# Bias of the last layer on VectorE, a new order of the last normalizations, SyncE as sender of the results, and four small moves in a one-core encoder and attention kernel

### What does this kernel compute?

```python
B, IN, HID, D, N, OUT, H = 512, 256, 256, 512, 4, 512, 8
sr, si = enc(er_...), enc(ei_...)     # gelu(layernorm(x @ W1.T + b1)) @ W2.T + b2, as [B, N, D]
qr, qi, kr, ki, vr, vi = heads(s @ W.T + b)                      # of sr and si, 8 heads of 64
ar = qr.kr + qi.ki ;  ai = qi.kr - qr.ki                         # per head, N x N
w = softmax(sqrt(ar ** 2 + ai ** 2 + 1e-08) * HD ** -0.5)
attn_r, attn_i = (w @ vr) @ Wo_r.T + bo_r, (w @ vi) @ Wo_i.T + bo_i
R = attn_r @ int_Wr - attn_i @ int_Wi ;  I = attn_r @ int_Wi + attn_i @ int_Wr
f = cos(arctan2(Ii * Rj - Ri * Ij, Ri * Rj + Ii * Ij)) * strength
sup_r, sup_i = sum_ij(f * R_j), sum_ij(f * I_j), both divided by
norm = sqrt(sum(sup_r ** 2 + sup_i ** 2) + 1e-08)
mr = sup_r @ meas_Mr.T - sup_i @ meas_Mi.T ;  mi = sup_r @ meas_Mi.T + sup_i @ meas_Mr.T
amp = sqrt(mr ** 2 + mi ** 2)
out = gelu(layernorm(amp @ post_W.T + post_b) * post_g + post_be)     # [512, 512]
```

### What was edited?

The diff has these parts. (1) `post`: the matmul with the diagonal of norms and the ScalarE activations that made the diagonals go; VectorE instead multiplies the product by 1/norm and adds the bias from PSUM into SBUF (`pos`), and works on from there. (2) The order of the last steps: `square(3)` stands ahead of `pos(0)`, `amp(3)` ahead of `norml(0)`, and the GELUs come later, in pairs. (3) SyncE issues the four result stores, not ScalarE. (4) `turn_back(c - 1)` stands after the last queries, not before them. (5) VectorE takes the last query tile from PSUM in two halves, and the scores of the first half wait for the first of them only. (6) The fourth transposition of the encoder stands after `Mv(1, 0)`. (7) The last pair of sum stores, `added_up(9)`, comes four weight loads later in SyncE's program. (8) A VectorE copy (`spread(1, 1)`) stands one step later.

```diff
@@ -72,7 +72,7 @@
...
-    steps = [("enc",), ("Mv", 0, 0), ("Mv", 0, 1), ("zv",), ("encT",), ("Mv", 1, 0), ("Mv", 1, 1), ("V", 0)]
+    steps = [("enc",), ("Mv", 0, 0), ("Mv", 0, 1), ("zv",), ("encT", 0, 1, 2), ("Mv", 1, 0), ("encT", 3), ("Mv", 1, 1), ("V", 0)]
     for n in (2, 3):
@@ -80,15 +80,14 @@
...
     for c in range(C):
-        if c:
-            steps += [("score", c - 1)]
         steps += [("qk", c, 0, 0), ("qk", c, 0, 1)]
...
             steps += [("turn", c - 1)]
-        steps += [("qk", c, 1, 0)]
+        steps += [("qk", c, 1, 0), ("qk", c, 1, 1)]
         if c:
             steps += [("turn_back", c - 1)]
-        steps += [("qk", c, 1, 1)]
+        if c < C - 1:
+            steps += [("score", c)]
     steps += [("score", C - 1), ("mix", 0), ("turn", C - 1), ("mix", 1), ("turn_back", C - 1), ("mix", 2), ("mix", 3)]
@@ -133,10 +132,10 @@
...
               ("meas", 2), ("evac", 2), ("super", u + 1), ("supT", u + 1), ("form", last, 0), ("form", last, 1), ("square", 0), ("square", 1), ("amp", 0), ("combine", 2),
-              ("amp", 1), ("square", 2), ("meas", last), ("moments", u + 1), ("norm", last), *(("diag", b) for b in range(BT)), ("amp", 2)]
-    steps += [("evac", last), ("post", 0), ("pos", 0), ("square", last), ("post", 1), ("norml", 0), ("amp", last), ("pos", 1), ("out", 0), ("post", 2),
-              ("norml", 1), ("pos", 2), ("norml", 2)]
-    return steps + [("post", last), ("out", 1), ("out", 2), ("pos", last), ("norml", last), ("out", last)]
+              ("amp", 1), ("square", 2), ("meas", last), ("moments", u + 1), ("norm", last), ("amp", 2)]
+    steps += [("evac", last), ("post", 0), ("square", last), ("pos", 0), ("post", 1), ("amp", last), ("norml", 0), ("pos", 1), ("norml", 1), ("post", 2),
+              ("pos", 2), ("out", 0), ("out", 1)]
+    return steps + [("post", last), ("pos", last), ("norml", 2), ("out", 2), ("norml", last), ("out", last)]
@@ -154,7 +153,7 @@
...
     if s == "encT":
-        return [(("encT", b), "gelu_ready", 4) for b in range(BT)]
+        return [(("encT", b), "gelu_ready", 4) for b in a]
     if s == "Mv":
@@ -169,7 +168,7 @@
...
         c, t, part = a
-        return [(("qk", c, t, n, e), "qk_by_dve" if e else "qk_by_act", 1 if e else 1 + t)
+        return [(("qk", c, t, n, e), "qk_by_dve" if e else "qk_by_act", 1 + ((t, n) == (1, N - 1)) if e else 1 + t)
                 for n in (2 * part, 2 * part + 1) for e in range(2)]
@@ -193,7 +192,7 @@
...
     if s == "post":
-        return [(("post", *a), "post_m", 1)]
+        return [(("post", *a), "post_sum", 1)]
     return []
@@ -287,7 +286,7 @@
...
         two = sb("two", [P, 1])
-        small = sb("small", [P, 88])
+        small = sb("small", [P, 84])
         rnorm = sb("rnorm", [P, BT])
@@ -350,8 +349,6 @@
...
         prow = R3[:, 6144:7680].rearrange("p (j f) -> p j f", j=3)
-
-        nd = R3[:, 7680:8192].rearrange("p (u b) -> p u b", u=BT)
         Ms = [ring[:, 2048 * j:2048 * (j + 1)].rearrange("p (k o) -> p k o", k=KD) for j in (0, 1, 2)]
@@ -600,7 +597,7 @@
...
                     to_add(9)
-                if n == WSLOTS + 5:
+                if n == WSLOTS + 9:
                     added_up(9)
@@ -620,6 +617,10 @@
...
             sp.dma_start(prow, rows[0:1, 512:2048].rearrange("o (j f) -> o j f", j=3).to_broadcast([P, 3, 512])).then_inc(sem("in_post"), 16)
+            for bt in range(BT):
+                sp.wait_ge(sem("gelu_out"), bt + 1)
+                sp.dma_start(out[bt * P:(bt + 1) * P, :], X[bt][:, 1536:2048]).then_inc(sem("outs"), 16)
+            sp.wait_ge(sem("outs"), 16 * BT)
@@ -658,7 +659,7 @@
...
                 if s == "encT":
-                    for b in range(BT):
+                    for b in a:
                         key = ("encT", b)
@@ -750,8 +751,12 @@
...
                     pe.wait_ge(sem("qk_by_act"), by_act - 1)
-                    read_of(pe, ("qk", c, 1, N - 1, 1))
+                    by_dve = emptied[number[("qk", c, 1, N - 1, 1)]][1]
+                    pe.wait_ge(sem("qk_by_dve"), by_dve - 1)
                     for gq in range(GQ):
+                        if gq == GQ // 2:
+
+                            pe.wait_ge(sem("qk_by_dve"), by_dve)
                         for x in range(2):
@@ -864,11 +869,8 @@
...
                     for k in range(KD):
-                        pe.matmul(bank(key), X[bt][:, 1024 + k * P:1024 + (k + 1) * P], Wp[:, k, :], start=k == 0, stop=False)
-
-                    pe.wait_ge(sem("in_post"), 16)
-                    pe.wait_ge(sem("diag_norm"), bt + 1)
-                    pe.matmul(bank(key), nd[:, bt], prow[:, 0], start=False, stop=True).then_inc(sem("tile_full"), 1)
+                        mm = pe.matmul(bank(key), X[bt][:, 1024 + k * P:1024 + (k + 1) * P], Wp[:, k, :], start=k == 0, stop=k == KD - 1)
+                    mm.then_inc(sem("tile_full"), 1)
@@ -924,9 +926,10 @@
...
                         act.activation(hT[:, 0, :, :, b * P:(b + 1) * P], gl[:, b, :].rearrange("p (e k b) -> p e k b", e=2, k=KH), ACT.Copy).then_inc(sem("h_hi_ready"), 1)
-                    act.wait_ge(sem("h_ready"), BT)
-                    act.wait_ge(sem("z_out1"), 16)
-                    act.dma_start(vb[:, 1], zd[1:2].to_broadcast([P, N, 512])).then_inc(sem("in_vb1"), 16)
+                    if BT - 1 in a:
+                        act.wait_ge(sem("h_ready"), BT)
+                        act.wait_ge(sem("z_out1"), 16)
+                        act.dma_start(vb[:, 1], zd[1:2].to_broadcast([P, N, 512])).then_inc(sem("in_vb1"), 16)
                 if s == "Mv" and a not in MV_DVE:
@@ -1099,13 +1102,6 @@
...
                     act.activation(small[:, 4 + bt:5 + bt], small[:, bt:bt + 1], ACT.Abs_reciprocal_sqrt).then_inc(sem("norm_a"), 1)
-                if s == "diag":
-                    (bt,) = a
-                    if bt == 0:
-
-                        full(act, ("attn", BT - 1, KD - 1, 1))
-                    act.wait_ge(sem("norm_ready"), bt + 1)
-                    act.activation(nd[:, bt], idn[:], ACT.Copy, scale=small[:, 84 + bt:85 + bt]).then_inc(sem("diag_norm"), 1)
                 if s == "square":
@@ -1121,9 +1117,6 @@
...
                     act.activation(X[bt][:, 1536:2048], X[bt][:, 512:1024], ACT.Gelu).then_inc(sem("gelu_out"), 1)
-                    act.wait_ge(sem("gelu_out"), bt + 1)
-                    act.dma_start(out[bt * P:(bt + 1) * P, :], X[bt][:, 1536:2048]).then_inc(sem("outs"), 16)
-            act.wait_ge(sem("outs"), 16 * BT)
@@ -1283,10 +1276,13 @@
...
                         dst = (QQ[:, 1, :] if t else KK[:, 1, :]).rearrange("p (s n b) -> p s n b", n=N, b=TB)[:, :, n, :]
-                        dve.tensor_scalar(dst, bank(key).rearrange("p (s b) -> p s b", b=TB), zc[:, t, 1, c, n:n + 1], None, ALU.add).then_inc(sem("qk_by_dve"), 1)
+                        src = bank(key).rearrange("p (s b) -> p s b", b=TB)
+
+                        for half in (slice(0, 16), slice(16, 32)) if (t, n) == (1, N - 1) else (slice(0, 32),):
+                            dve.tensor_scalar(dst[:, half], src[:, half], zc[:, t, 1, c, n:n + 1], None, ALU.add).then_inc(sem("qk_by_dve"), 1)
                     if st in sums_at:
                         add_up(sums_at[st])
-                    if (c, t, part) == (C - 2, 1, 1):
+                    if (c, t, part) == (C - 1, 0, 0):
                         spread(1, 1)
@@ -1468,7 +1464,6 @@
...
                     step(refine(rnorm[:, bt:bt + 1], x, y_, "norm_v", t), "norm_v")
-                    dve.tensor_tensor(small[:, 84 + bt:85 + bt], x, rnorm[:, bt:bt + 1], ALU.mult).then_inc(sem("norm_ready"), 1)
                 if s == "square":
@@ -1486,16 +1481,19 @@
...
                 if s == "pos":
-
                     (bt,) = a
+                    pos = X[bt][:, 0:512]
+                    dve.wait_ge(sem("in_post"), 16)
                     full(dve, ("post", bt))
+                    dve.scalar_tensor_tensor(pos, bank(("post", bt)), rnorm[:, bt:bt + 1], prow[:, 0], ALU.mult, ALU.add).then_inc(sem("post_sum"), 1)
+                    dve.wait_ge(sem("post_sum"), bt + 1)
                     st_, ag = small[:, 32 + 6 * bt:38 + 6 * bt], small[:, 12 + 2 * bt:14 + 2 * bt]
-                    step(dve.bn_stats(st_, bank(("post", bt))), "post_s")
+                    step(dve.bn_stats(st_, pos), "post_s")
                     step(dve.bn_aggr(ag, st_), "post_s")
-                    dve.scalar_tensor_tensor(small[:, 24 + bt:25 + bt], small[:, bt:bt + 1], EPS, ag[:, 1:2], ALU.mult, ALU.add).then_inc(sem("var_post"), 1)
+                    dve.tensor_scalar(small[:, 24 + bt:25 + bt], ag[:, 1:2], EPS, None, ALU.add).then_inc(sem("var_post"), 1)
                 if s == "norml":
                     (bt,) = a
-                    pos, pon = bank(("post", bt)), X[bt][:, 512:1024]
+                    pos, pon = X[bt][:, 0:512], X[bt][:, 512:1024]
```

### Where does the old version spend its time?

How to read it: one execution, slowest core, us unless ns; L and a number is a source line. 1 busy time by engine, 2 the same in 40 slices (tenths; PEclk the granted TensorE clock), 3 DMA queues, 4 the chain that set the end, 5 groups by cost and what they waited for, 6 DMA issues and landing times.

```text
span 695.3 us, 10503 instructions
## 1 busy us (share of the span) xinstructions
PE 667.4 (96%) x4424; PEld 560.4 (81%) x4424; DVE 441.5 (64%) x614; ACT 264.4 (38%) x369; POOL 137.5 (20%) x94
## 2 busy tenths in 40 slices
PE   7899999999999999999899989999999999999994
PEld 6588887887887878778888878888888888899861
DVE  4963343454113374756680469986999899699876
ACT  3551020211225465554652242534244363323435
POOL 1532031123216858554320000000000000000000
PEclk9999999999999999999999999999999999999998
DMA  7456326572013218692125992096018304880001
GB/s 273 161 221 225 122 121 234 206 267 81 1 63 120 62 67 210 147 218 90 57 76 235 265 377 84 17 342 246 0 54 304 127 1 133 304 335 1 1 1 61
DMA packets 20991, 102.70 MB, mean 148 GB/s; under 512 B 2496, under 2 KB 2752, under 8 KB 14032
## 3 DMA queue, kind: packets, MB, share of 16 engines
q1 hardware_dynamic: 17472, 89.95, 38.3%
q10 hardware_dynamic: 3472, 12.08, 4.4%
HBM read 79.98 MB, written 22.04 MB: 147 GB/s over the span
## 4 chain that ended last, share of the span: by engine, by line
PE 81%; DVE 8%; POOL 4%; ACT 2%; issue 2%; DMA 1%; SPq 0%; ACTq 0%; DVEq 0%
PE bank L634 46%; PE bank L827 24%; PE bank L850 6%; PE bank L765 3%; POOL sq L1541 2%; POOL sq L1538 2%; DVE R L1208 1%; DMA ring<-in_wv 1%; DVE R L1351 1%; DVE R L1170 1%; DVE R_split L1355 1%; PE bank L711 1%; DVE R L1286 0%; PE bank L859 0%; PE bank L867 0%
## 5 line engine op out<-in xcount | busy, mean ns | idle before, releaser
L634 PE MATMUL bank<-R_split 128*128 128x512 f32 x1136 | 273.2, 392 | 1.3 <-DVE R_split L1355 1.0
L634 PEld LDWEIGHTS bank<-R_split 128*128 128x128 f32 x1136 | 213.4, 189 | 48.4 <-issue 2.8
L827 PE MATMUL bank<-R 128*128 128x256 f32 x768 | 168.7, 382 | 2.4 <-issue 2.4
L827 PEld LDWEIGHTS bank<-R 128*128 128x128 f32 x768 | 146.5, 192 | 22.8 <-issue 2.8
L634 PE MATMUL bank<-R_split,ring_split 128*128 128x512 f32 x400 | 103.3, 392 | 0.0
L634 PEld LDWEIGHTS bank<-R_split,ring_split 128*128 128x128 f32 x400 | 74.9, 188 | 15.8 <-issue 0.2
L1518 POOL TENSOR_TENSOR R_split<-ring,R_split 128x1024 fp32r<-128x1024 f32 x17 | 43.5, 2585 | 121.0 <-ACT R_split L897 106.7
L1271 DVE COPY R<-bank 128x512 f32<-128x512 f32 x16 | 11.1, 692 | 62.0 <-PE bank L634 59.7
L850 PE MATMUL bank<-R,ring 128*128 128x128 f32 x384 | 43.4, 275 | 0.8 <-ACT R L1097 0.8
L850 PEld LDWEIGHTS bank<-R,ring 128*128 128x128 f32 x384 | 43.2, 192 | 1.1 <-issue 1.0
L953 ACT ACTIVATE R<-bank 128x512 f32<-128x512 f32 x16 | 9.6, 598 | 79.2 <-PE bank L634 73.1
(11 more groups left out here) (147 smaller groups left out, 751.6 us busy)
## 6 DMA issues: line engine op xcount, KB each, us to landing
R<-weight_sums SPq DMA_DIRECT2D x23, 1024.0 KB, 6.0
R<-in_wint SPq DMA_DIRECT2D x21, 1024.0 KB, 6.0
weight_sums<-R SPq DMA_DIRECT2D x20, 512.0 KB, 3.2
values<-R ACTq DMA_DIRECT2D x16, 512.0 KB, 2.6
R<-values SPq DMA_DIRECT2D x8, 1024.0 KB, 14.7
ring<-in_wv SPq DMA_DIRECT2D x2, 1024.0 KB, 6.6
ring<-in_w2i SPq DMA_DIRECT2D x2, 1024.0 KB, 7.2
ring<-in_wk SPq DMA_DIRECT2D x2, 1024.0 KB, 7.0
```

The costliest lines, as they stand in the source:

```text
L634: mm = pe.matmul(dst, lhs[x], rhs[y], start=start and n == 0, stop=stop and n == 2)
L827: mm = pe.matmul(bank(key)[:, n * EC:(n + 1) * EC], A[:, q, k, at:at + P], wp_[place][:, n, k, :], start=k == 0 and n == 0, stop=k == KD - ...
```

### How fast was the old version?

| | us |
|---|---|
| median of three executions | 696.27 (694.75 to 697.75) |
| the profiled execution, own time | 697.11 |
| its span in the trace | 695.3 |
| PE busy | 667.4 (96%) |
| DVE busy | 441.5 (64%) |
| ACT busy | 264.4 (38%) |
| POOL busy | 137.5 (20%) |
| chain that ended last | PE 81%, DVE 8%, POOL 4%, ACT 2%, issue 2%, DMA 1% |

### Did it help?

New time over old: 1.0084, so slower.

The changed kernel takes 703.50 us (median of 20 executions, 697.86 to 706.43) against 697.62 us before, timed beside it (20 executions): a ratio of 1.0084, with a 95% interval of 1.0065 to 1.0102. It is slower by 0.8%, 5.9 us by the medians. The profiled execution has a span of 700.3 us (before 695.3 us), so this pair of traces shows 5.0 us of it.

The account below looks back on a forecast made before the run. TensorE is busy for 96% of the span, so only its gaps and the end can be won. 696.3 - 2.7 (scores) - 0.6 (tail) + 3.0 (late store) = 696.0, stated as 695.4 us; range 691.8 to 698.8 us.

Parts of the forecast that it names:

- the mechanism of the loss: Block 1: late sum store holds ScalarE until about 463 us, so VectorE's result comes about 472.5 us, TensorE wanting it at 470.71.
- the size of that loss: Block 1, late store: 3 us lost, about 2 us of TensorE stall and about 1 us for a lowered clock.
- The stall: TensorE in block 1 waits for VectorE's result, expected about 472.5 us but wanted at 470.71 us: about 2 us.
- the landing: Last pair of sum stores: issued at about 454 us, landing 9.1 us later, behind a 2 MB transfer and a load.
- The clock: TensorE behind the block 1 stall: about 1 us more, as behind the 403 us stall, clock 0.57 for 4 us.
- The gain in the score phase: Scores: half evictions and transposition back falling into TensorE's gaps, 1.4 + 1.0 + 0.3 less something, about 2.7 us gained.
- something: Last score group: an unsized deduction from the score gain, because the moved copy holds VectorE up.
- The tail: End of kernel: VectorE gets four more passes of about 0.75 us but idles some 6 us there; 0.6 us gained.
- The last reciprocal root: Tail: ScalarE's table load before the last reciprocal root stays in the chain.
- The encoder transposition: Fourth encoder transposition: gains nothing, since the product put before it waits for the same bank.
- without any stall: Case in which the late store causes no TensorE stall: 692.8 us.
- the way to it: Strongest way to slower: store lands at 467 us, TensorE stalls 6 us, VectorE stays behind, 700 us; slower had chance 0.12.

### Why was the prediction wrong?

The forecast was no change beyond half a per cent, 695.4 us with a range of 691.8 to 698.8 us. Measured were 703.50 us against 697.62 us, 0.8% slower.

**The main cause.** One line moved the last pair of sum stores four weight loads later in SyncE's program. There the stores stand behind SyncE's wait for the end of the projection of block 1, behind a load of 2 MB and behind another load. ScalarE waits for these stores before it may copy the first transposed result of that block. It idled for 15.25 us, VectorE then idled for 12.74 us, and TensorE for 4.28 us, and block 1 took 71.7 us instead of 64.1 us. The kernel before with this one move alone took 706.23 us against 697.33 us (ratio 1.0116), the whole change without it 694.18 us (ratio 0.997), and the whole change with the stores one load earlier, ahead of SyncE's wait and of both loads, 696.38 us (ratio 0.9968). No run put the stores behind that wait but ahead of the loads, so what each of them costs is not shown.

**What was right: the mechanism of the loss.** The prediction said that the late store holds ScalarE at that copy, that ScalarE's weights hold VectorE, that the super unit comes too late for TensorE's transposition, and that TensorE's clock falls after the wait. Each link stands in the trace. It is the wait and not the traffic: 1 MB of stores added at the same place, for which ScalarE did not wait, left the time at 697.01 us against 697.33 us, and block 1 at 64.1 us. At most a wait of 0.68 us for a weight load, which that kernel does not have, may be owed to traffic.

**The step that failed: the size of that loss.** It was put at 3 us (2 us of stall and 1 us of lowered clock) and is 7.5 us in block 1. By the times at which TensorE starts each piece, the 7.5 us are these: it comes to the transposition 1.08 us later in the block, it stalls there for 4.28 us, the next 96 matmuls and the wait behind them take 2.26 us more, and the projection 0.1 us less.

1. The stall, 4.28 us instead of 2 us. A part lay in the reading of the rows. In the kernel before, with the copy at 450.34 us, the weights and VectorE's result follow like this:

```profile
453.67 2.08 ACT L1089 ACTIVATE R<-R,stc 128x256 f32<-128x256 f32 x4 [2.74 <-DVE R L1428]
...
455.85 3.25 DVE L1438 SCALAR_TENSOR_TENSOR R<-R,stc 128x256 f32<-128x256 f32 x8 [0.24 <-ACT R L1089]
```

ScalarE's weights start 0.5 us after a copy that is late (464.23 and 464.72 us in the changed kernel), VectorE 2.18 us after them, and its result is there 7.57 us later. The prediction put the copy at about 463.1 us. By these rows that gives a result at 473.3 us and not at 472.5 us, and a stall of 2.6 us.

The rest is the landing. It was taken as 9.1 us, the median of four such stores, counted from the first of two stores. ScalarE's copy came 11.7 us after that issue (452.55 to 464.23 us), since the pair takes 0.92 us to issue and landed 11.0 us after its issue. From 448.3 to 464.2 us the core moved 5.0 MB (260 GB/s for 3.9 us, 381 for 3.4, 288 for 3.5, 334 for 5.1), while the two loads ahead of the stores and the stores themselves are 4.2 MB, so loads issued behind the stores were moving too. The Trainium skill says (DMA: Bandwidth & Descriptors, Queues, rings and completion order) that the descriptors of one ring start in order, but that completion is not in order of issue over the queue; the 5.0 MB against 4.2 MB agree with this. But neither the full queue nor these loads explain the 11.0 us: the 1 MB of extra stores, behind the same 3 MB, landed in 9.2 us, and the core moved 5.5 MB in the same stretch. Why the real ones took 1.8 us longer stays open. Counted from the start of block 1, the copy came 2.6 us later than forecast and TensorE reached the transposition 1.1 us later, so the 2.6 us of stall become some 4.1 us, near the 4.28 us measured.
2. The clock. It was put at 1 us. The 96 matmuls behind the stall took 22.57 us, at a granted clock of 0.62 for the first 4.5 us (a mean between the levels of 1.2 and 2.4 GHz), where 96 without a stall take 20.89 us: 1.7 us. The earlier stall of 2.43 us in the kernel before already showed this price, 22.52 us for its 96 (`405.38 22.52 PE bank L827 x96` in the chain), and the clock of 0.57 for 4 us that the prediction itself named is 1.7 us by 4 x 0.43. So the row had the right number and it was not used.
3. What lies around the stall was put at nothing. The load issued behind the stores came 0.68 us late, the largest part of the 1.08 us. At the next projection VectorE was still behind, 0.21 us of wait.

**The gain in the score phase was put at 2.7 us and is 0.7 us.** Two of its terms came true. The waits before the first three groups of scores fell from 2.7 us to 1.6 us in all, and the waits of 1.0 us at the transposition back are gone. Two others went the other way. The wait before the last scores rose from 0.9 us to 1.6 us, and the waits at the first of a group's two transpositions rose from 1.3 us to 2.1 us, which the forecast did not have. In time, it is 0.27 us ahead of the first scores, 59.99 us instead of 62.03 us from there to the third group, and then 73.05 us instead of 71.44 us to the first projection (285.51 to 358.56 us, and 288.73 to 360.17 us), so 1.6 us are given back. The lines of the changed kernel:

```profile
285.51 7.27 PE L770 MATMUL bank<-R 64*64 64x128 f32 x256 [0.51 <-ACT R L977]
...
286.04 4.17 DVE L1163 TENSOR_TENSOR R<-ring,msk 128x2048 f32<-128x2048 f32 x1
...
288.25 2.55 POOL L1536 TENSOR_TENSOR sq<-sq 128x256 f32<-128x256 f32 x1 [0.19 <-ACT sq L987]
...
304.69 0.30 PE L780 MATMUL bank<-idn,ring 128*128 128x128 f32 x1 [0.79 <-DVE ring L1300]
...
305.78 2.28 DVE L1163 TENSOR_TENSOR R<-ring,msk 128x2048 f32<-128x2048 f32 x1
...
315.63 2.85 DVE L1282 TENSOR_SCALAR R<-bank,zc 128x512 f32<-128x512 f32 x5
...
318.18 4.05 PE L770 MATMUL bank<-R 64*64 64x128 f32 x140 [1.59 <-DVE R L1282]
```

And of the kernel before, where the third scores start at 288.73 us:

```profile
288.54 3.74 DVE L1170 TENSOR_TENSOR R<-ring,msk 128x2048 f32<-128x2048 f32 x1
...
291.40 1.47 POOL L1538 TENSOR_TENSOR sq<-sq 128x256 f32<-128x256 f32 x1 [1.27 <-ACT sq L984]
```

In both kernels a long copy on VectorE runs beside GpSimd's first addition for the third group, and the addition ends 0.59 us after the copy. Before, it was the copy that the change moves, and it ended 3.55 us after the scores began. Now it is the copy behind the transposition back, it ends 4.70 us after them, and the addition ends 1.15 us later too. That lateness is still there at the last scores, which start 32.67 us after the third ones instead of 31.50 us. The moved copy now stands at 305.78 us and pushes VectorE's softmax behind it, so in the last group five evictions stand in a row at 315.63 us and TensorE waits 1.59 us instead of 0.9 us. The prediction named "something" for this last point and gave it next to nothing. Both are read from the traces; neither copy was put back alone.

**The tail was put at 0.6 us and gained 1.1 us.** VectorE has four passes more (0.75 us each) and still less idle time, 6.5 us of 46.15 us where it had 10.5 us of 47.25 us, and ScalarE loads a table three times there and not five times. The last reciprocal root waits, as forecast, for its table: load at 693.44 us, root at 694.73 us, though its variance was there at 692.53 us. The Trainium skill gives 1283 ns for such a load (ScalarE: Activation LUTs, What ACT_TABLE_LOAD costs); the trace has 1.28 us and agrees. Which of the parts brought the 1.1 us was not tried.

Both gains repeat. Counted by start times, the tail is 47.4 us in the three traces with the old tail and 46.3 us in the three with the new one, and the stretch from the first scores to the first projection is 133.5 to 133.6 us in the three traces with the old order and 133.0 to 133.4 us in the three with the new one.

**The encoder transposition gained nothing**, as forecast: TensorE waits 2.6 us at the same place where it waited 2.2 us, now with a matmul of the product and not with a transposition. Of the 1.5 us that the changed kernel's trace was ahead at block 1, the part beyond the score phase's 0.7 us is of the size that the encoder varies by from execution to execution (below), and is not claimed for the change.

**The sum.** From 695.4 us to 703.50 us the loss in block 1 makes 4.5 us and the score phase 2.0 us, and the tail takes 0.5 us off. The forecast's own sum was 696.0 us and was rounded down by 0.6 us, on the ground that the stall may be smaller. The kernel before took 697.62 us beside the changed one and not 696.3 us, another 1.3 us. These make 7.9 of the 8.1 us. The forecast's "without any stall" should read 693.0 us, not 692.8 us.

**The chances.** Slower had 0.12, and the way to it, a store that lands later than assumed, was named with 700 us. The landing was the median of four stores of another stretch, and the gain in the score phase left nearly nothing for what the moved parts would delay. So the upper side deserved far more.

### What carries over to other kernels?

A transfer issued from a queue that also waits for other things has two neighbours that set its time: the waits ahead of it in that engine's program, and whoever waits for its landing. Before a store is moved later, look for the next blocking wait in the issuing program and stay ahead of it: here a move by three loads was free and the fourth, behind such a wait and a 2 MB load, cost 7.5 us. Look too at how much time the waiting chain has in hand: here VectorE's result was ready 7.3 us before TensorE wanted it (463.42 and 470.71 us), and the late stores made it 12.5 us later. When a stall of TensorE is priced, add what the lowered clock takes behind it, from the nearest stall of the same trace (here 1.6 us behind a stall of 2.4 us, 1.7 us behind one of 4.3 us, and 2.2 us behind one of 4.3 us in the kernel with only the stores moved, where the 96 matmuls took 23.05 us). And do not take a landing as exact: two pairs of stores of the same size, issued at the same place behind the same loads, landed in 9.2 and in 11.0 us.

### What did the runs show of the hardware?

The encoder has two lengths, with the same code. Of the six traces four have the long one and two the short one, among them both kinds for the code of the kernel before and for that of the changed one. In the trace of the changed kernel VectorE's eight normalizations take 10.95 us, in that of the changed kernel with the stores at the old place 6.84 us (the two do not differ before 380 us). Changed kernel first, then the other:

```profile
21.34 10.95 DVE L1201 TENSOR_SCALAR R<-R 128x256 f32<-128x256 f32 x8
22.64 9.51 POOL L1516 TENSOR_TENSOR R_split<-ring,R_split 128x1024 fp32r<-128x1024 f32 x4 [4.72 <-ACT R_split L899]
```

```profile
20.64 6.84 DVE L1201 TENSOR_SCALAR R<-R 128x256 f32<-128x256 f32 x8
22.00 5.01 POOL L1516 TENSOR_TENSOR R_split<-ring,R_split 128x1024 fp32r<-128x1024 f32 x2 [4.79 <-ACT R_split L899]
27.43 4.71 POOL L1516 TENSOR_TENSOR R_split<-ring,R_split 128x1024 fp32r<-128x1024 f32 x2 [0.43 <-ACT R_split L899]
```

Where GpSimd's four subtractions follow each other without a gap (22.64 to 32.15 us), VectorE ends right behind the last of them, at 32.29 us. Where a gap of 0.43 us parts them, VectorE ends at 27.48 us, in the gap's wake, and TensorE's wait of 2.6 us at that place is gone. The Trainium skill (SBUF — State Buffer, SBUF: two separate sides) describes a port pair that VectorE and GpSimd take by an exclusive lock for a whole instruction; the ends at 32.15 and 32.29 us, and at 27.01 and 27.48 us, agree with it, but no run here took GpSimd's work away to show it. It is one reason why traces with the same code so far differ before the first attention projection, which starts at 356.12 and 358.56 us in these two. It is not the only one: a third trace of that code (the stores one load earlier) has the long normalizations and starts it at 360.05 us, as the 24 matmuls behind its wait of 2.43 us took 7.36 us instead of 5.69 us. So the shares above are measured inside a stretch and not from the start.
